# Look-ups of tiles 5 to 10 tied to the transposes, and four GpSimd memsets in front of each tile from 10 to 20

## The chip, the core and the metric

The kernel runs on one core of a Trainium2 chip. The metric is device time in microseconds (us) of one execution. The engines are called as the profile calls them: PE is TensorE (PEld its weight loads), DVE is VectorE, ACT is ScalarE, POOL is GpSimd, SP is SyncE, which here only issues transfers.

## What is computed

A recommendation tower for a batch of 1024. Each sample has 32 ids, one for each of 32 tables of 64-wide rows. Every pair of looked-up rows (496 pairs) is joined by its own 64 by 64 matrix, and the results go through three dense layers. The reference, cut to that:

```
e = jnp.stack([tbl_0[ids[:, 0]], tbl_1[ids[:, 1]], ..., tbl_31[ids[:, 31]]], axis=1)
p = emb_inputs[:, ROW]                                  # 496 pairs
q = emb_inputs[:, COL]
kp = jnp.einsum('bpj,ipj->bpi', p, kernel)
outputs = jnp.sum(kp * q, axis=-1)
h = jnp.concatenate([z, dense_ctx], axis=1)
h = jnp.maximum(h @ W_top1 + b_top1, 0.0)
h = jnp.maximum(h @ W_top2 + b_top2, 0.0)
y = h @ W_top3
```

## The kernel before

The batch is cut into 4 blocks of 256 samples, and the 32 fields into 16 tiles of 2 fields, so that 64 tiles are looked up in all. In this text "tile m" is the m-th of these 64 in the order of work: tiles 0 to 15 belong to the first block, 16 to 31 to the second. Tiles 0, 1 and 4 are made by products with a 0/1 matrix on PE; each of the other 61 is fetched by POOL with four indirect DMAs (2 fields by 2 halves of 128 samples), L420 in the code, which are called look-ups here.

The way of one tile: POOL issues its four look-ups, they land in `nat`; PE transposes them (L645) as soon as the semaphore `gathered` says that they are there, and counts up `transposed`; ACT copies the result from PSUM into `rows` (L491, L493). Only then can PE do the products of this tile with the earlier ones: pieces of 8 matmuls at L691 (or L698, L712), of which DVE multiplies each by the other field's rows (L608, L619), and which PE adds up at L725 and L731 with a selection matrix.

The order of all this is fixed when the kernel is built, by the class `Plan`: its list `PLAN.order` holds the pieces, and `before` and `behind` say at which piece the next tile is transposed. PE, ACT and DVE each run through this list in order. Nothing on PE overtakes: a transpose whose look-ups have not landed holds up every piece behind it. Tiles 0 to 15 are transposed one at a time, from tile 16 on two at a time.

POOL runs through the tiles by number. What may hold it up: `IN_STEP`, a table of tiles that wait for a count of `transposed`; for other tiles from 8 on a wait until the tile 7 numbers in front is transposed (the ring `nat` has 8 places); and pacing waits on `u_ready` and `summed` (`PLAN.in_front`), which keep look-ups from running far ahead of PE's pieces. The plan's own costs take no part in `IN_STEP`: neither `Plan` nor the order of PE, DVE, ACT and SP depends on it. SP loads the pair matrices into `k_sb` in steps that wait for `transposed`, and the dense layers' weights when the first block is done.

Of the kernel before, what the change touches and what calls it, by code (L numbers as in the profile page):

```python
# [8 lines left out]
P = 128  # L9
# [94 lines left out]
def tile_at(m):  # L104
    b, tile = divmod(m, TILES)
    return b, FRONT[tile] if b == 0 and tile < len(FRONT) else tile
# [16 lines left out]
def lane_count(m):  # L123

    return 32 * SUBS * (m // LANES + (m % LANES not in BY_PRODUCT))
# [2 lines left out]


AHEAD = 30  # L130
IN_STEP = {5: 4}


def pieces_in_front(m):
# [159 lines left out]
def tower(nc, ids, first_ids, tables, kern, dense, w1, b1, w2, b2, w3, out):  # L294
    f32, f32r, u32 = mybir.dt.float32, mybir.dt.float32r, mybir.dt.uint32
    ALU, ACT = mybir.AluOpType, mybir.ActivationFunctionType
    with ExitStack() as ctx:
        def sb(name, shape, dt=f32):
            return ctx.enter_context(nc.sbuf_tensor(name, shape, dt))
# [4 lines left out]
        def sem(name):  # L304
            return ctx.enter_context(nc.semaphore(name))
# [2 lines left out]
        rows = sb("rows", [P, TILES, BATCH])  # L308
        nat = sb("nat", [P, RING, SUBS, P])
        nat01 = sb("nat01", [P, 2, SUBS, 2, P])  # L310
        prod = sb("prod", [P, PRING, 2, 2, SIZE])

        with nc.sbuf_tensor("id_row", [1, 2 * SIZE * PRODUCTS], f32r) as id_row, nc.sbuf_tensor("one_row", [1, PART], f32r) as one_row:
# [56 lines left out]
        small_ids_in, small_table_in = sem("small_ids_in"), [sem(f"small_table_in{t}") for t in range(PRODUCTS)]  # L370
        one_line_ready, one_row_ready, ids_copied, id_row_ready, ids_spread = sem("one_line_ready"), sem("one_row_ready"), sem("ids_copied"), sem("id_row_ready"), sem("ids_spread")
        sel_zero, sel_ready = sem("sel_zero"), sem("sel_ready")
        gathered = [sem(f"gathered{s}") for s in range(LANES)]
        transposed, rows_ready, by_self_in = sem("transposed"), sem("rows_ready"), sem("by_self_in")
        k_in = [sem(f"k_in{n}") for n in range(TILES)]
# [7 lines left out]
        def nat_of(m, s):  # L383

            b, tile = tile_at(m)
            return nat01[:, b % 2, s, tile, :] if tile < 2 else nat[:, m % RING, s, :]
# [5 lines left out]
        @block.gpsimd  # L392
        def _(pool):
            nc.gpsimd.memset(ident[:], 0.0).then_inc(ident_zero, 1)
            pool.wait_ge(ident_zero, 1)
            nc.gpsimd.affine_select(out=ident[:], in_=ident[:], compare_op=ALU.not_equal, fill=1.0, base=0,
                                    pattern=[[-1, P]], channel_multiplier=1).then_inc(ident_ready, 1)
            nc.gpsimd.iota(row_number[:], [[1, CHUNKS]], base=0, channel_multiplier=CHUNKS,
                           allow_small_or_imprecise_dtypes=True).then_inc(row_number_ready, 1)
            pool.wait_ge(ids_in, 16)  # L400
            for m in range(LOOKED_UP):
                if m in BY_PRODUCT:
                    continue
                b, tile = tile_at(m)
                if m in IN_STEP:
                    pool.wait_ge(transposed, IN_STEP[m])
                elif m >= LANES:
                    pool.wait_ge(transposed, m - LANES + 1)
                if tile == 0 and b >= 2:
                    pool.wait_ge(prod_ready, AT[b - 2, None, NP - 1] + 1)  # L410
                for n in range(SUBS):
                    for h in range(2):
                        _, pieces, quads = PLAN.in_front(m, 2 * n + h)
                        if pieces:
                            pool.wait_ge(u_ready, pieces)
                        if quads:
                            pool.wait_ge(summed, quads)
                        f = 2 * tile + h
                        col = (b * SUBS + n) * FIELDS + f
                        pool.indirect_dma_start(  # L420
                            nat_of(m, n)[:, h * EMBED:(h + 1) * EMBED], None, tables[f],
                            bass.IndirectOffsetOnAxis(ids_sb[:, col:col + 1], 0)).then_inc(gathered[m % LANES], 16)
            for m in range(LOOKED_UP - LANES, LOOKED_UP):
                pool.wait_ge(gathered[m % LANES], lane_count(m))
# [428 lines left out]
```

## Time and profile before

| | us |
|---|---|
| median of 3 runs | 426.06 |
| lowest and highest run | 425.7, 427.61 |
| the profiled execution, its own time | 427.05 |
| its span (first to last instruction) | 425.3 |
| PE busy | 413.1 |
| DVE busy | 302.5 |
| ACT busy | 259.3 |
| POOL busy | 231.7 |

The span is what the trace covers; 1.75 us of the profiled execution lie outside it. Busy times of different engines overlap. POOL's busy time is nearly all look-ups.

### The profile page before, as it was taken

The numbers are of one execution on the slowest core, as the hardware profiler recorded it, in microseconds if no ns is written. First come the engines' busy times: TensorE is split into PE (matmuls) and PEld (weight loads), VectorE is DVE, ScalarE is ACT, GpSimd is POOL, SyncE is SP. The second block draws the span as 40 slices with busy tenths as digits, with TensorE's granted clock in tenths as the row PEclk, the third lists the DMA queues.
The fourth block names the chain that finished last, engine by engine and source line by source line (L and its number), as shares of the span: only waits on it lengthen the run. The fifth ranks groups of instructions, "written<-read, shape, count | busy, mean of one in ns | idle before, by whom it ended". The sixth has DMA issues, their size and how long they took to land.

```text
span 425.3 us, 10184 instructions
## 1 busy us (share of the span) xinstructions
PE 413.1 (97%) x3421; PEld 248.0 (58%) x3421; DVE 302.5 (71%) x293; ACT 259.3 (61%) x1874; POOL 231.7 (54%) x251
## 2 busy tenths in 40 slices
PE   7878999999989999999999999999999999999997
PEld 4554565666664666566666665566656665654442
DVE  6657797888885788887888888787888887850000
ACT  6457778678777677737677777466977773001122
POOL 6577777776764767666677666767667300000000
PEclk9999999999998999999999999999999999999999
DMA  6656661311191113111311122111311020000000
GB/s 173 203 159 183 193 204 34 78 27 26 25 225 19 26 23 77 26 25 24 77 27 29 23 48 53 26 24 36 65 26 29 17 50 2 2 2 0 2 0 1
DMA packets 18267, 24.31 MB, mean 57 GB/s; under 512 B 6388, under 2 KB 11768, under 8 KB 17959
## 3 DMA queue, kind: packets, MB, share of 16 engines
q1 hardware_dynamic: 10406, 15.64, 12.6%
q0 software_dynamic: 7808, 8.01, 10.3%
q8 instruction: 28, 0.46, 0.4%
q14 instruction: 25, 0.20, 0.2%
HBM read 19.44 MB, written 0.00 MB: 46 GB/s over the span
## 4 chain that ended last, share of the span: by engine, by line
PE 96%; DMA 1%; issue 1%; POOL 1%; ACT 1%; POOLq 0%
PE u_ps L691 42%; PE z_ps L725 15%; PE u_ps L712 11%; PE z_ps L731 7%; PE u_ps L772 7%; PE t_ps L645 4%; PE u_ps L792 3%; PE u_ps L698 2%; PE z_ps L667 2%; DMA nat<-tbl,ids_sb 1%; PE t_ps L667 1%; PE u_ps L634 0%; POOL nat L420 0%; PE u_ps L652 0%; PE t_ps L678 0%
## 5 line engine op out<-in xcount | busy, mean ns | idle before, releaser
L420 POOL DMA_INDIRECT nat<-tbl,ids_sb x244 | 230.5, 945 | 102.8 <-issue 48.7
L608 DVE TENSOR_TENSOR prod<-u_ps,rows 128x1024 f32<-128x1024 f32 x184 | 217.3, 1220 | 68.7 <-PE u_ps L691 68.7
L505 ACT ACTIVATE pass_prod<-pass_prod 128x64 f32<-128x64 f32 x896 | 214.3, 243 | 25.8 <-DVE pass_prod L619 25.8
L691 PE MATMUL u_ps<-rows,k_sb 64*128 64x256 f32 x1472 | 186.8, 392 | 0.0
L691 PEld LDWEIGHTS u_ps<-rows,k_sb 64*128 64x128 f32 x1472 | 135.0, 188 | 76.1 <-DVE prod L608 41.0
L505 ACT ACTIVATION_READ_ACCUMULATOR pass_prod<-pass_prod 128x1 f32 x896 | 169.4, 189 | 0.0
L619 DVE TENSOR_TENSOR pass_prod<-u_ps,nat 128x1024 f32<-128x1024 f32 x56 | 67.9, 1215 | 2.2 <-PE u_ps L712 2.2
L725 PE MATMUL z_ps<-prod,sel 128*32 128x512 f32 x512 | 68.5, 607 | 0.0
L712 PE MATMUL u_ps<-k_sb,rows 64*128 64x256 f32 x448 | 57.9, 378 | 0.6 <-ACT rows L493 0.6
L493 ACT ACTIVATE rows<-t_ps 128x512 f32<-128x512 f32 (+1 forms) x38 | 19.7, 519 | 56.6 <-PE t_ps L645 56.3
L712 PEld LDWEIGHTS u_ps<-k_sb,rows 64*128 64x128 f32 x448 | 43.1, 187 | 6.7 <-issue 1.9
L731 PE MATMUL z_ps<-prod,sel 128*32 128x256 f32 x512 | 33.9, 385 | 0.0
L645 PE MATMUL t_ps<-ident,nat 128*128 128x128 f32 x122 | 21.4, 289 | 6.8 <-DMA nat<-tbl,ids_sb 4.2
L772 PE MATMUL u_ps<-zT,rows 128*128 128x512 f32 x64 | 27.7, 594 | 0.0
L645 PEld LDWEIGHTS t_ps<-ident,nat 128*128 128x128 f32 x122 | 12.7, 141 | 19.8 <-issue 14.2
L731 PEld LDWEIGHTS z_ps<-prod,sel 128*32 128x32 f32 x512 | 13.6, 109 | 14.7 <-DVE prod L608 4.5
L772 PEld LDWEIGHTS u_ps<-zT,rows 128*128 128x128 f32 x64 | 12.1, 190 | 15.2 <-issue 15.2
L725 PEld LDWEIGHTS z_ps<-prod,sel 128*32 128x32 f32 x512 | 10.1, 108 | 17.4 <-issue 9.6
L563 ACT ACTIVATE k_sb<-u_ps,b_sb 128x512 f32<-128x512 f32 x8 | 5.5, 687 | 22.4 <-PE u_ps L772 22.4
L514 ACT ACTIVATE zT<-z_ps 128x256 f32<-128x256 f32 x4 | 1.5, 378 | 23.5 <-PE z_ps L731 23.5
L792 PE MATMUL u_ps<-k_sb,rows 128*128 128x512 f32 x32 | 13.9, 592 | 0.0
L611 DVE TENSOR_TENSOR prod<-u_ps,by_self 128x1024 f32<-128x1024 f32 x8 | 9.8, 1220 | 1.8 <-PE u_ps L698 1.8
(50 smaller groups left out, 83.3 us busy)
## 6 DMA issues: line engine op xcount, KB each, us to landing
by_self<-rows SPq DMA_DIRECT2D x32, 128.0 KB
nat<-tbl,ids_sb POOLq DMA_INDIRECT x244
k_sb<-kern SPq DMA_DIRECT2D x3, 768.0 KB
k_sb<-kern SPq DMA_DIRECT2D x2, 640.0 KB, 4.6
k_sb<-kern SPq DMA_DIRECT2D x1, 1152.0 KB, 5.2
k_sb<-kern SPq DMA_DIRECT2D x2, 512.0 KB, 4.0
rows<-w SPq DMA_DIRECT2D x1, 1024.0 KB
rows<-tbl SPq DMA_DIRECT2D x4, 224.0 KB
```

The source lines that it names most:

```text
L420: pool.indirect_dma_start(nat_of(m, n)[:, h * EMBED:(h + 1) * EMBED], None, tables[f], bass.IndirectOffsetOnAxis(ids_sb[:, col:col + 1], 0 ...
L493: nc.scalar.activation(rows[:, tile:tile + count, cols_of(b)], t_ps[:, 0:count].rearrange("p t n c -> p t (n c)"), ACT.Copy).then_inc(rows ...
L505: op = nc.scalar.activation(of, of, ACT.Copy, accum_out=z_nat[:, b % 2, s, row:row + 1])
L608: nc.vector.tensor_tensor(to, u, by.unsqueeze(1).to_broadcast([P, 2, 2, SIZE]), ALU.mult).then_inc(prod_ready, 1)
L619: nc.vector.tensor_tensor(pass_prod[:, k % CRING], u, by.to_broadcast([P, 2, 2, SIZE]), ALU.mult).then_inc(prod_ready, 1)
L645: op = nc.tensor.transpose(t_ps[:, t, s, :], nat_of(m + t, s), ident[:])
L691: op = nc.tensor.matmul(u[:, h, :], k_sb[part, k_of(d), side, :], rows[part, tile, cols_of(b)], start=True, stop=True)
L712: op = nc.tensor.matmul(u_ps[:, n % URING, h, t, :], rows[part, first + t, at:at + P], k_sb[part, k].rearrange("p s n -> p (s n)"), start= ...
L725: op = nc.tensor.matmul(z_ps[32 * k:32 * k + 32, :, :], sel[:, 30 - 2 * slot:62 - 2 * slot], prod[:, (a + k // 2) % PRING, k % 2], start=s ...
L731: op = nc.tensor.matmul(z_ps[32 * k:32 * k + 32, 0, :], sel[:, 30 - row:62 - row], prod[:, (a + k // 2) % PRING, k % 2, side], start=slot ...
L772: op = nc.tensor.matmul(h_ps(n), w1_sb[:, r * (HID1 // P) + m, :], zT[:, r, cols], start=r == 0, stop=r == ZROWS - 1)
L792: op = nc.tensor.matmul(h_ps(8 + n), w2_sb[:, g * (HID2 // P) + m, :], h1T(g, cols), start=g == 0, stop=g == HID1 // P - 1)
```

## The change

`IN_STEP` gets five more entries: tile 6 waits until 6 tiles are transposed (that is, until tile 5 is), and so on up to tile 10, which waits for tile 9. For tile 5 nothing changes. In front of each tile from 10 to 20, POOL runs four memsets over a new tensor `zeros` (128 by 128, f32), and waits for each to be done before the next instruction. Nobody reads `zeros`.

```diff
 AHEAD = 30
-IN_STEP = {5: 4}
+IN_STEP = {5: 4, 6: 6, 7: 7, 8: 8, 9: 9, 10: 10}
+PAUSED, PAUSE = range(10, 21), 4
...
+        zeros = sb("zeros", [P, P])
...
+        zeros_there = sem("zeros_there")
...
                 b, tile = tile_at(m)
+                if m in PAUSED:
+                    for n in range(PAUSE):
+                        nc.gpsimd.memset(zeros[:], 0.0).then_inc(zeros_there, 1)
+                        pool.wait_ge(zeros_there, (m - PAUSED[0]) * PAUSE + n + 1)
                 if m in IN_STEP:
                     pool.wait_ge(transposed, IN_STEP[m])
```

The instructions of PE, DVE, ACT and SP stand in the same order as before; only POOL's row changes. At tiles 6 and 7 (tables 12 and 13, then 4 and 5) POOL's row was this before:

```order
L420 DMA nat<-tbl_12,ids_sb 128x64
L420 DMA nat<-tbl_13,ids_sb 128x64
L420 DMA nat<-tbl_12,ids_sb 128x64
L420 DMA nat<-tbl_13,ids_sb 128x64
L420 DMA nat<-tbl_4,ids_sb 128x64
L420 DMA nat<-tbl_5,ids_sb 128x64 [waits u_ready]
```

And it is this now (seven lines further down in the file):

```order
L427 DMA nat<-tbl_12,ids_sb 128x64 [waits transposed]
L427 DMA nat<-tbl_13,ids_sb 128x64
L427 DMA nat<-tbl_12,ids_sb 128x64
L427 DMA nat<-tbl_13,ids_sb 128x64
L427 DMA nat<-tbl_4,ids_sb 128x64 [waits transposed]
L427 DMA nat<-tbl_5,ids_sb 128x64 [waits u_ready]
```

The first look-up of tile 6 and of tile 7 had no wait, and now each has one on `transposed`. At tiles 10 and 11 (tables 20 and 9, then 22 and 23) POOL's row was this before:

```order
L420 DMA nat<-tbl_20,ids_sb 128x64 [waits u_ready,transposed]
L420 DMA nat<-tbl_9,ids_sb 128x64 [waits summed,u_ready]
L420 DMA nat<-tbl_20,ids_sb 128x64 [waits summed,u_ready]
L420 DMA nat<-tbl_9,ids_sb 128x64 [waits summed,u_ready]
L420 DMA nat<-tbl_22,ids_sb 128x64 [waits summed,u_ready,transposed]
L420 DMA nat<-tbl_23,ids_sb 128x64 [waits summed,u_ready]
```

And it is this now:

```order
L410 MEMSET zeros 128x128
L410 MEMSET zeros 128x128 [waits zeros_there] x3
L427 DMA nat<-tbl_20,ids_sb 128x64 [waits u_ready,transposed,zeros_there]
L427 DMA nat<-tbl_9,ids_sb 128x64 [waits summed,u_ready]
L427 DMA nat<-tbl_20,ids_sb 128x64 [waits summed,u_ready]
L427 DMA nat<-tbl_9,ids_sb 128x64 [waits summed,u_ready]
L410 MEMSET zeros 128x128
L410 MEMSET zeros 128x128 [waits zeros_there] x3
L427 DMA nat<-tbl_22,ids_sb 128x64 [waits u_ready,summed,transposed,zeros_there]
L427 DMA nat<-tbl_23,ids_sb 128x64 [waits summed,u_ready]
```

Four memsets stand in front of each tile, in a chain of waits on themselves, and ahead of the wait on `transposed`. Of tile 10 that wait has become a stricter one (9 transposed before means 10 now); that of tile 11 is as before.

## Rows read from the trace of the kernel before

**Rows 1.** The page: span, and the engines' busy time (share of the span).

```profile
span 425.3 us, 10184 instructions
PE 413.1 (97%) x3421; PEld 248.0 (58%) x3421; DVE 302.5 (71%) x293; ACT 259.3 (61%) x1874; POOL 231.7 (54%) x251
```

**Rows 2.** PE's waits: line, waited for, us in total, times, longest.

```profile
PE t_ps L645 <- DMA nat<-tbl,ids_sb: 4.2, 2, 2.6
PE t_ps L645 <- issue: 1.9, 1, 1.9
```

**Rows 3.** Timeline of PE: start, us, line, out<-in, count [idle before <-releaser].

```profile
16.15 0.41 PE L645 MATMUL t_ps<-ident,nat 128*128 128x128 f32 x2 [0.57 <-ACT rows L493]
23.04 0.44 PE L645 MATMUL t_ps<-ident,nat 128*128 128x128 f32 x2
28.87 0.44 PE L645 MATMUL t_ps<-ident,nat 128*128 128x128 f32 x2 [2.61 <-DMA nat<-tbl,ids_sb]
33.69 0.44 PE L645 MATMUL t_ps<-ident,nat 128*128 128x128 f32 x2 [1.59 <-DMA nat<-tbl,ids_sb]
40.77 0.44 PE L645 MATMUL t_ps<-ident,nat 128*128 128x128 f32 x2
45.29 0.44 PE L645 MATMUL t_ps<-ident,nat 128*128 128x128 f32 x2
50.51 0.44 PE L645 MATMUL t_ps<-ident,nat 128*128 128x128 f32 x2
...
106.40 0.66 PE L645 MATMUL t_ps<-ident,nat 128*128 128x128 f32 x4
115.30 0.66 PE L645 MATMUL t_ps<-ident,nat 128*128 128x128 f32 x4
...
123.60 2.00 PE L691 MATMUL u_ps<-rows,k_sb 64*128 64x256 f32 x16
128.39 0.63 PE L645 MATMUL t_ps<-ident,nat 128*128 128x128 f32 x4 [1.93 <-issue]
128.95 1.36 PE L725 MATMUL z_ps<-prod,sel 128*32 128x512 f32 x8
130.25 3.34 PE L691 MATMUL u_ps<-rows,k_sb 64*128 64x256 f32 x16
...
134.38 1.06 PE L725 MATMUL z_ps<-prod,sel 128*32 128x512 f32 x8
```

**Rows 4.** Timeline of POOL, same columns: memsets at the start, and some look-ups.

```profile
0.74 0.20 POOL L394 MEMSET ident<- 128x128 f32 x1 [0.29 <-POOLq L809]
1.19 0.64 POOL L396 TENSOR_SCALAR_AFFINE_SELECT ident<-ident 128x128 f32<-128x128 f32 x1 [0.24 <-POOL ident L394]
...
16.83 0.94 POOL L420 DMA_INDIRECT nat<-tbl,ids_sb  x1 [3.73 <-PE t_ps L645]
...
21.83 0.95 POOL L420 DMA_INDIRECT nat<-tbl,ids_sb  x1 [0.30 <-issue]
...
25.57 0.94 POOL L420 DMA_INDIRECT nat<-tbl,ids_sb  x1 [0.30 <-issue]
...
45.55 0.94 POOL L420 DMA_INDIRECT nat<-tbl,ids_sb  x1 [0.30 <-PE u_ps L691]
...
111.59 0.94 POOL L420 DMA_INDIRECT nat<-tbl,ids_sb  x1 [0.30 <-issue]
...
118.79 0.94 POOL L420 DMA_INDIRECT nat<-tbl,ids_sb  x1 [0.95 <-PE u_ps L691]
...
181.13 0.95 POOL L420 DMA_INDIRECT nat<-tbl,ids_sb  x1 [0.31 <-PE u_ps L691]
```

**Rows 5.** The chain that ended last, in order of time: start, us, what.

```profile
25.57 3.25 DMA nat<-tbl,ids_sb
...
30.57 3.08 DMA nat<-tbl,ids_sb
```

**Rows 6.** Stretches of PE: us, busy (count), granted clock, DMA share, GB/s.

```profile
26.50:27.50 1.00, 0.00 (x0) 1.00 0.90 342
...
117.00:127.00 10.00, 9.46 (x96) 1.00 0.97 235
...
129.00:130.00 1.00, 1.00 (x9) 0.79 0.07 14
130.00:131.00 1.00, 1.00 (x8) 0.50 0.10 18
...
133.00:134.00 1.00, 1.00 (x12) 1.00 0.00 0
```

**Rows 7.** PE's transposes later on, from its timeline.

```profile
183.85 0.66 PE L645 MATMUL t_ps<-ident,nat 128*128 128x128 f32 x4
```

## The prediction

> **What bounds the kernel now.** The page comes first: PE is busy in 413.1 of 425.3 us, 97%, and no other engine in more than 71% [rows 1]. So time is lost only where PE stands still or runs slowly, and anything that makes PE wait adds to the end, since its order is fixed and there is almost no gap to make up in. PE's table of waits is read next: its largest entry is the look-ups' landing, 4.2 us in two waits, and a third wait of 1.9 us at the same line [rows 2]. The timeline of PE gives the places: in front of the transposes of tile 6 at 28.87 (2.61 us), of tile 7 at 33.69 (1.59 us), and of tiles 24 and 25 at 128.39 (1.93 us) [rows 3]. The first two are put down to look-ups; the third is put down to no engine, but it is the same line, and in the 10 us ahead of it the DMA engines were full, 0.97 busy at 235 GB/s [rows 6], so I read it as look-ups that landed late behind other transfers. So POOL already limits PE early on, although it is busy in only 54% of the span. The timeline of POOL shows why: from 16.83 on the look-ups start every 1.25 us without a break, 5.0 us for a tile (21.83 to 25.57 for the four of tile 6, 3.75 from first to last), and from the last of tile 10 at 45.55 to the last of tile 23 at 111.59 it takes 66.0 us for 13 tiles, 5.1 each [rows 4]. PE meanwhile goes from the transposes of tile 10 at 50.51 to those of tile 22 at 115.30 in 64.8 us [rows 3]. POOL and PE run at almost the same pace here, with POOL just in front: what is added to POOL in this stretch has hardly any cover.
>
> The slack of a tile can be worked out. From the last look-up's start to its landing the chain has 3.25 us for tile 6 and 3.08 for tile 7, under the load of the pair matrices' transfers [rows 5]; to PE's start it is 3.3 and 3.1, and I take 3.2. Tile 10's last look-up at 45.55 would so allow a transpose at 48.75, and PE came at 50.51: slack 1.8 us.
>
> **The waits in step (tiles 6 to 10).** When a wait on a transpose is the one that counts, POOL's next look-up starts 0.7 us after that transpose starts: 16.15 to 16.83 for tile 5 [rows 3, 4]. So a tile that waits for the one in front costs 0.7 + 3.75 + 3.2 = 7.65 us from transpose to transpose, a closed circle of POOL, DMA and PE. PE's own work between transposes is 7.08 us from tile 7 to tile 8, 4.52 from 8 to 9 and 5.22 from 9 to 10 [rows 3], always less, so the circle decides. Tile 5 stays at 23.04; five circles later the transpose of tile 10 starts at 23.04 + 5 x 7.65 = 61.3, against 50.51: **+10.8 us**. Ends: the landing took at most 3.3 in the waits for tiles 6 and 7; at its shortest it is no more than the 2.7 us from 181.13 to the transpose at 183.85, which did not have to wait [rows 4, 7]. By 2.7 the circle is 7.15 and the term 8.3; by 3.3 it is 11.3. A gain is excluded, as the wait can only hold look-ups back. I take 3.2, for the transfers that load the DMA engines now lie in the same stretch, tied to the same transposes. Nothing but look-ups is queued behind the waiting instruction on POOL, and only PE's transposes wait for these.
>
> **The memsets (tiles 10 to 20).** Eleven times four. Those in front of tile 10 run while POOL would wait for the transpose of tile 9 anyway (from its last look-up about 4 us), so they cost nothing up to that. The other ten groups lie straight in POOL's run. The trace has one memset of the same shape: it starts at 0.74, shows 0.20 us, and the instruction that waits for it starts at 1.19 [rows 4]. In a chain of waits each memset so takes 0.45 us, and a group 4 x 0.45 = 1.8 us beside the 1.25 of the look-up in front. Ends: 0.20 each if the waits cost nothing, 0.8 a group; and 1.25 each, the spacing of POOL's look-ups, 5.0 a group. I take 1.8, because the row at 0.74 is the same instruction with the same kind of wait behind it.
>
> A rule of the Trainium skill bears on which of the two numbers to take: Perfetto Trace Analysis, section GPSIMD Engine Instruction, says to time GpSimd instructions by the distance of their starts and not by the span that is reported. By the reported 0.20 a group would be 0.8 us and the total 447, by the distance 0.45 it is 1.8 and 457.
>
> From tile 10's last look-up, 3.2 us ahead of its transpose, to that of tile 23 POOL now needs 13 x 5.0 + 10 x 1.8 = 83.0 us. The landing falls out, since it stands at both ends. PE's own 64.8 us for the same stretch is far less, so the transposes of tiles 22 and 23 come 83.0 us after tile 10's: **+18.2 us** (ends 8.2 and 50.2). The pacing waits do not add: the last look-up of tile 23 started at 111.59, without waiting, 5.2 us after the transposes of tile 20 at 106.40 [rows 3, 4]; now it starts about 7 us after them.
>
> **PE's clock.** After the wait at 128.39 the granted clock read 0.79 and then 0.50 (the lower of the two levels, 1.2 of 2.4 GHz) and was back at 133 [rows 6]. It cost 3.34 us for 2.00 and 1.36 for 1.06, together 1.6 us [rows 3]. After the waits of 2.61 and 1.59 us it did not fall (1.00 at 26.5) [rows 6]. In the changed kernel PE will wait some 4.4 us for tile 6 and about as long for tile 7, so I expect falls. Most are hidden, because PE then waits for the next tile anyway; between tiles 7 and 8 PE's 7.08 us fill the circle's 7.65 but for 0.6, so 1.6 more push tile 8 back by **+1.0 us**. Ends: nothing, and three such pushes uncovered, 4.9.
>
> **The rest of the run.** Behind tile 23 no memsets stand. Before, tile 25's look-ups were held by the pacing, 0.95 us at 118.79 [rows 4], which follows PE's pieces and moves with them; so does the wait at 128.39. From there on PE had no more waits of this kind, so nothing is won back: the shift stays to the end.
>
> **Sum.** 10.8 + 18.2 + 1.0 = 30.0 us on the profiled execution's 427.05 (span 425.3): **457 us**. That execution stands 1.0 us above the median of the runs shown, within their spread.
>
> **The rivals.**
> 1. *Cheap memsets.* If a group costs 0.8 us, the second term is 8.2 and the time 447; if POOL hides them altogether, it is 0.2 and 439. For it speaks the row's 0.20, against it that the next instruction came only after 0.45. Chance 0.10.
> 2. *Dear memsets.* If each needs the 1.25 us of a look-up, a group is 5.0, the term 50.2 and the time 489. For it: POOL's look-ups never come closer than that; against it: the memset at 0.74 did. Chance 0.06.
> 3. *PE at half clock all through.* If each wait lets the clock fall and it stays down, PE's work grows by 3.34/2.00 = 1.67. PE's own work from 23.04 to 115.30 is 92.3 - 4.2 = 88.1 us [rows 2, 3]; times 1.67 it is 147, tile 22 comes at 170 and not 115.30, +55: 482 us. Against it: in busy work the clock came back within 4 us [rows 6]. Chance 0.06. The Trainium skill's TensorE: Matmul & The Clock Gate, section HAM oscillation, tells of such a kernel, where a DMA wait in each tile made the clock fall each time.
> 4. *The waits in step are met already.* If `transposed` were always there when POOL comes, only the memsets would count, about 18: 445. Against it: tile 6's first look-up started at 21.83, before tile 5's transpose at 23.04. Chance 0.03.
> 5. *Not slower.* The one place where holding look-ups back could help is 128.39: tiles 24 and 25 land late there, and the wait and the slow clock after it cost 1.93 + 1.6 = 3.5 us. If the shifted look-ups missed the transfers that they met there, and the shift before it were covered, the time would be 423.5. It decides only if the shift reaching tile 22 is under 3.5 us, that is, if the slack takes nearly all; tile 10's slack is 1.8 us, and its last look-up comes 12.5 us later. Chance 0.03.
>
> **The numbers.** The forecast, both terms at about their size (a group of memsets at 1.2 to 2.8 us, 450 to 468), has the remaining 0.72. The range 445 to 470 holds it, rival 4, and the dearer half of rival 1, and leaves out the rest of that and rivals 2, 3 and 5, under 0.2 together. Half a per cent, 2.1 us, is about what a measurement of this kernel can tell from no change: slower by more 0.97, within 0.02, faster by more 0.01.
>
> **What would show it.** POOL's first look-up of tiles 6 to 10 should each show a wait on PE's L645, transposes of tiles 5 to 10 should lie some 7.6 us apart, with PE waiting about 4 us for tiles 6 and 7; the memsets should start some 0.45 us apart; tile 10 should be transposed near 62 and tile 22 near 145; and from there to the end PE should take as long as before (310 us). The likeliest error is the price of a memset, which enters forty times; next, a landing time that is not 3.2; and a clock that falls where PE has no wait left to hide it.

## The result, and the profile after

The changed kernel takes 449.75 us (median of 9 runs, 448.82 to 452.32), the kernel before 425.88 us (10 runs): ratio 1.0563, 95% interval 1.0539 to 1.0587. It is 23.9 us slower, where 31 above that median (457) were forecast. The profiled execution has a span of 447.5 us, 22.2 more than before. The page's first part and PE's waits, to be held beside [rows 1, 2]:

```profile
span 447.5 us, 10238 instructions
PE 418.6 (94%) x3421; PEld 251.1 (56%) x3421; DVE 302.6 (68%) x293; ACT 259.2 (58%) x1874; POOL 240.8 (54%) x295
```

```profile
PE t_ps L652 <- DMA nat<-tbl,ids_sb: 15.4, 8, 3.7
PE t_ps L652 <- issue: 7.4, 4, 3.9
```

PE's waits for look-ups have gone from 4.2 us in two to 15.4 in eight, and those put down to "issue" at the same line from 1.9 to 7.4. Together that is 16.7 us; PE's busy time has grown by 5.5, with the same instructions. Idle time and slow work make up the 22.2.

The transposes in PE's timeline (L652 now), tiles 5 to 10, then tile 22 and tile 24, to be held beside [rows 3]:

```profile
23.04 0.44 PE L652 MATMUL t_ps<-ident,nat 128*128 128x128 f32 x2
...
30.00 0.44 PE L652 MATMUL t_ps<-ident,nat 128*128 128x128 f32 x2 [3.73 <-DMA nat<-tbl,ids_sb]
...
36.88 0.44 PE L652 MATMUL t_ps<-ident,nat 128*128 128x128 f32 x2 [1.96 <-DMA nat<-tbl,ids_sb]
...
47.04 0.44 PE L652 MATMUL t_ps<-ident,nat 128*128 128x128 f32 x2 [1.38 <-DMA nat<-tbl,ids_sb]
...
53.95 0.44 PE L652 MATMUL t_ps<-ident,nat 128*128 128x128 f32 x2 [2.33 <-DMA nat<-tbl,ids_sb]
...
61.42 0.44 PE L652 MATMUL t_ps<-ident,nat 128*128 128x128 f32 x2 [0.55 <-DMA nat<-tbl,ids_sb]
...
139.54 0.63 PE L652 MATMUL t_ps<-ident,nat 128*128 128x128 f32 x4 [1.12 <-issue]
...
152.28 0.63 PE L652 MATMUL t_ps<-ident,nat 128*128 128x128 f32 x4 [1.60 <-issue]
```

The shift of a tile is its start now less its start in [rows 3]: 1.1 us at tile 6, 10.9 at tile 10 (61.42 for 50.51), 24.2 at tile 22 (139.54 for 115.30), 23.9 at tile 24, 22.2 at the end. So all of it comes in two stretches, tiles 6 to 10 (+10.9) and tiles 10 to 22 (+13.3), and 2.0 are given back behind tile 22.

POOL's timeline at tiles 7, 8, 10, 11 and 23, beside [rows 4]:

```profile
30.71 0.94 POOL L427 DMA_INDIRECT nat<-tbl,ids_sb  x1 [2.28 <-PE t_ps L652]
...
34.46 0.94 POOL L427 DMA_INDIRECT nat<-tbl,ids_sb  x1 [0.31 <-issue]
37.59 0.94 POOL L427 DMA_INDIRECT nat<-tbl,ids_sb  x1 [2.19 <-PE t_ps L652]
...
41.34 0.94 POOL L427 DMA_INDIRECT nat<-tbl,ids_sb  x1 [0.30 <-issue]
...
51.49 0.94 POOL L427 DMA_INDIRECT nat<-tbl,ids_sb  x1 [0.30 <-issue]
52.42 1.01 POOL L410 MEMSET zeros<- 128x128 f32 x4
55.16 0.95 POOL L427 DMA_INDIRECT nat<-tbl,ids_sb  x1 [1.72 <-issue]
...
58.90 0.94 POOL L427 DMA_INDIRECT nat<-tbl,ids_sb  x1 [0.30 <-issue]
59.83 1.01 POOL L410 MEMSET zeros<- 128x128 f32 x4
61.45 0.95 POOL L427 DMA_INDIRECT nat<-tbl,ids_sb  x1 [0.60 <-POOL zeros L410]
...
136.94 0.94 POOL L427 DMA_INDIRECT nat<-tbl,ids_sb  x1 [0.30 <-issue]
```

The first look-ups of tiles 7 and 8 are released by PE's transposes, 0.7 us after these start (30.00 to 30.71, 36.88 to 37.59): the closed circle. The wait that the code otherwise has for tile m (from 8 on) asks for m - 7 transposed tiles, that is, for tile m - 8: tile 10 waited for 3 transposed tiles before (not for 9) and waits for 10 now, so the entries of tiles 8 to 10 cut POOL's lead from eight tiles to one. A group of four memsets takes 1.01 us from the first's start to the last's end, and the step from the look-up in front (58.90) to the one behind (61.45) is 2.55 us for 1.25 without memsets: a group costs **1.30 us**. From the last look-up of tile 10 (58.90) to that of tile 23 (136.94) POOL takes 78.0 us.

The granted clock around two of PE's waits (stretch, PE busy, clock, DMA share, GB/s), first tile 7's at 35 to 37, then tile 24's at 151 to 152:

```profile
37.00:38.00 1.00, 1.00 (x6) 0.75 0.00 0
38.00:39.00 1.00, 1.00 (x8) 0.50 0.00 0
39.00:40.00 1.00, 1.00 (x8) 0.50 0.62 183
40.00:41.00 1.00, 1.00 (x8) 0.54 0.81 225
41.00:42.00 1.00, 1.00 (x10) 1.00 0.74 184
...
152.00:153.00 1.00, 0.72 (x8) 1.00 0.16 23
153.00:154.00 1.00, 1.00 (x10) 1.00 0.06 10
```

Behind tile 7 the clock falls to the lower level and is back at 41, as it did behind tile 24 before [rows 6]. Behind tile 24 it now stays at the upper level.

### The profile page after: what moved, and what is told of

It reads as the page before. It is cut to its first block, busy times and chain, and to the rows that moved or that the text cites. A ratio compares the mean times of both kernels' runs of the same rounds, so it can differ in the third digit from the quotient of the medians.

```text
span 447.5 us, 10238 instructions
## 1 busy us (share of the span) xinstructions
PE 418.6 (94%) x3421; PEld 251.1 (56%) x3421; DVE 302.6 (68%) x293; ACT 259.2 (58%) x1874; POOL 240.8 (54%) x295
## 4 chain that ended last, share of the span: by engine, by line
PE 83%; POOL 6%; issue 5%; DMA 4%; ACT 0%; POOLq 0%
PE u_ps L698 36%; PE z_ps L732 13%; PE u_ps L719 9%; PE z_ps L738 7%; PE u_ps L779 6%; POOL nat L427 6%; PE t_ps L652 4%; DMA nat<-tbl,ids_sb 4%; PE u_ps L799 3%; PE u_ps L705 2%; PE t_ps L674 1%; PE z_ps L674 1%; PE u_ps L641 0%; PE u_ps L659 0%; PE t_ps L685 0%
## 5 line engine op out<-in xcount | busy, mean ns | idle before, releaser
L615 DVE TENSOR_TENSOR prod<-u_ps,rows 128x1024 f32<-128x1024 f32 x184 | 217.4, 1220 | 89.1 <-PE u_ps L698 89.1
L698 PE MATMUL u_ps<-rows,k_sb 64*128 64x256 f32 x1472 | 189.7, 397 | 0.0
L698 PEld LDWEIGHTS u_ps<-rows,k_sb 64*128 64x128 f32 x1472 | 136.7, 190 | 76.9 <-DVE prod L615 38.9
L719 PE MATMUL u_ps<-k_sb,rows 64*128 64x256 f32 x448 | 59.1, 383 | 0.6 <-ACT rows L500 0.6
L719 PEld LDWEIGHTS u_ps<-k_sb,rows 64*128 64x128 f32 x448 | 44.1, 191 | 7.0 <-issue 1.9
L652 PE MATMUL t_ps<-ident,nat 128*128 128x128 f32 x122 | 21.6, 292 | 23.5 <-DMA nat<-tbl,ids_sb 15.4
L652 PEld LDWEIGHTS t_ps<-ident,nat 128*128 128x128 f32 x122 | 12.9, 142 | 37.1 <-DMA nat<-tbl,ids_sb 19.6
L732 PEld LDWEIGHTS z_ps<-prod,sel 128*32 128x32 f32 x512 | 10.2, 109 | 18.2 <-DVE prod L615 9.4
```

The lines of the kernel that those rows point to most:

```text
L615: nc.vector.tensor_tensor(to, u, by.unsqueeze(1).to_broadcast([P, 2, 2, SIZE]), ALU.mult).then_inc(prod_ready, 1)
L652: op = nc.tensor.transpose(t_ps[:, t, s, :], nat_of(m + t, s), ident[:])
L698: op = nc.tensor.matmul(u[:, h, :], k_sb[part, k_of(d), side, :], rows[part, tile, cols_of(b)], start=True, stop=True)
L719: op = nc.tensor.matmul(u_ps[:, n % URING, h, t, :], rows[part, first + t, at:at + P], k_sb[part, k].rearrange("p s n -> p (s n)"), start= ...
L732: op = nc.tensor.matmul(z_ps[32 * k:32 * k + 32, :, :], sel[:, 30 - 2 * slot:62 - 2 * slot], prod[:, (a + k // 2) % PRING, k % 2], start=s ...
```

## The experiments

All are compared with the kernel before on the same chip: 425.88 us for the first four, 426.43 us for the others. The theory is that of the prediction with the sizes that the trace has now shown: up to tile 10 a closed circle of POOL, landing and PE; from there POOL at 5.0 us a tile and 1.30 a group of memsets.

**The waits in step alone.** The edit to the changed kernel:

```diff
-PAUSED, PAUSE = range(10, 21), 4
+PAUSED, PAUSE = range(0), 4
```

> The waits in step for tiles 6 to 10 alone, without the memsets. Theory (a closed circle of POOL, landing and PE up to tile 10, and behind it POOL at 5.0 us a tile): tile 10 is transposed at about 61.4, as in the changed kernel; its last look-up starts at 58.9, that of tile 23 65.0 later at 123.9, and with 2.5 us of landing the transposes of tile 22 start at 126.4, 11.1 later than before, so about 437 us, or 1.6 less if the slow clock behind tile 24's wait does not come back. Rival (the look-ups run far enough ahead that the waits in step are made up for by tile 22, and the memsets alone cost the time): 426 to 428 us.

Measured: 436.57 us, ratio 1.0293 (1.0232 to 1.0354). The rival is out: nothing made up for the late start. PE's timeline at tiles 5, 10, 22 and 24:

```profile
23.70 0.44 PE L652 MATMUL t_ps<-ident,nat 128*128 128x128 f32 x2
...
60.54 0.44 PE L652 MATMUL t_ps<-ident,nat 128*128 128x128 f32 x2 [1.66 <-DMA nat<-tbl,ids_sb]
...
125.82 0.66 PE L652 MATMUL t_ps<-ident,nat 128*128 128x128 f32 x4
139.12 0.63 PE L652 MATMUL t_ps<-ident,nat 128*128 128x128 f32 x4 [2.14 <-issue]
```

From tile 10 to tile 22 it takes 65.3 us for 64.8 before: without memsets POOL keeps up, and the shift of tile 10 is carried on to the end.

**The memsets alone.**

```diff
-IN_STEP = {5: 4, 6: 6, 7: 7, 8: 8, 9: 9, 10: 10}
+IN_STEP = {5: 4}
```

> The memsets alone, without the five waits in step. Theory (1.30 us more per group, nothing covers it but the slack of about 2.5 us that a tile has when it lands in 2.5): tile 9's last look-up starts at 40.6 as before, eleven groups and 14 tiles later that of tile 23 at 40.6 + 14 x 5.0 + 11 x 1.3 = 124.9, the transposes of tile 22 at 127.4, 12.1 later than before, so about 438 us. Together with the run of the steps alone the two parts then add up to about the whole change, 24. Rival (the memsets cost only because the steps left POOL without slack): 426 to 430 us.

Measured: 437.33 us, ratio 1.0274 (1.0233 to 1.0316). The memsets cost time without the steps as well. The two parts alone add 10.7 and 11.5 us, 22.2 of the whole change's 23.9: nearly the sum. The rest of 1.7 is less than the interval of the steps alone (2.6 us to either side), so that it is there at all is not shown. It would fit the slack of POOL in front of PE, which the memsets alone can use up (eleven groups by 1.30 are 14.3), while with the steps it is gone: in this trace tile 10 is transposed 27.1 us behind tile 5 (23.79 to 50.89), before 27.5, so the group in front of it costs nothing there.

**Eight memsets for four.**

```diff
-PAUSED, PAUSE = range(10, 21), 4
+PAUSED, PAUSE = range(10, 21), 8
```

> The changed kernel with eight memsets for four in each group. Theory (each memset in its chain of waits costs about 0.27 us of POOL, and POOL sets the pace from tile 10 to 22): ten groups by 4 x 0.27 = 10.7 us more than the changed kernel, about 460 us; the group in front of tile 10 stays hidden. Rival (what a group costs is a change between look-ups and memsets, paid once): as the changed kernel, 450 us. By 0.45 us for each memset, as the prediction had it: 18 more, 468 us.

Measured: 460.13 us, ratio 1.0814 (1.0786 to 1.0842), 10.4 above the changed kernel. POOL's timeline in front of tile 11:

```profile
58.91 0.94 POOL L427 DMA_INDIRECT nat<-tbl,ids_sb  x1 [0.30 <-issue]
59.85 2.05 POOL L410 MEMSET zeros<- 128x128 f32 x8
62.51 0.95 POOL L427 DMA_INDIRECT nat<-tbl,ids_sb  x1 [0.61 <-POOL zeros L410]
```

The step is 3.60 us for 2.55 with four, so each further memset costs 0.26 us, and ten groups of four more 10.5: what was measured. What a group costs once is 1.30 - 4 x 0.26 = 0.26 us, so most of the price is by the memset, and only 0.26 of it by the change from look-ups to memsets; and POOL's time goes to the end one for one.

**Memsets of one column.**

```diff
-                        nc.gpsimd.memset(zeros[:], 0.0).then_inc(zeros_there, 1)
+                        nc.gpsimd.memset(zeros[:, 0:1], 0.0).then_inc(zeros_there, 1)
```

> The changed kernel with memsets over one column of zeros for 128 columns. Theory (a memset's price is its own run, 0.20 us by the trace, of which a one-column one at the start shows 0.10): 0.1 us less for each of forty, about 4 us less than the changed kernel, 446 us. Rival (the price is the handing on from one to the next through the semaphore): no change, 450 us.

Measured: 446.25 us, ratio 1.0477 (1.0447 to 1.0507), 3.5 below the changed kernel's median. POOL's timeline at the same place:

```profile
59.35 0.94 POOL L427 DMA_INDIRECT nat<-tbl,ids_sb  x1 [0.30 <-issue]
60.28 0.59 POOL L410 MEMSET zeros<- 128x1 f32 x4
61.58 0.94 POOL L427 DMA_INDIRECT nat<-tbl,ids_sb  x1 [0.71 <-POOL zeros L410]
```

The step is 2.23 us for 2.55, 0.08 less for each memset, ten groups 3.2. So of the 0.26 us of a memset about a third goes with its columns; the larger part stays with a memset that writes next to nothing.

**No wait in step at all, the opposite of the change.** The edit to the kernel before:

```diff
-IN_STEP = {5: 4}
+IN_STEP = {}
```

> The opposite of the change: the kernel before without the one wait in step that it had (tile 5 for four transposes). Theory (PE waits early on because POOL starts the look-ups late, so holding back only costs): tile 5's look-ups start at 13.4 for 16.8, the waits of 2.6 and 1.6 us in front of tiles 6 and 7 go, and the kernel takes about 4 us less than before, 422. Rival (held look-ups leave the DMA engines to the tables and pair matrices that PE needs first, and what is won at tiles 6 and 7 is lost there): 425 to 429 us.

Measured: 424.71 us, ratio 0.9958 (0.9936 to 0.998): 1.7 us less, under half of what the theory gave. Four of its 12 runs took 422.4 to 423.4 us, about as the theory had it, and the other eight 424.3 to 425.5; the profiled one is of the eight. PE's timeline at tiles 6 and 7, and the DMA load in between:

```profile
26.64 0.44 PE L645 MATMUL t_ps<-ident,nat 128*128 128x128 f32 x2 [0.29 <-DMA nat<-tbl,ids_sb]
...
32.23 0.44 PE L645 MATMUL t_ps<-ident,nat 128*128 128x128 f32 x2 [2.37 <-DMA nat<-tbl,ids_sb]
```

```profile
29.00:30.00 1.00, 0.86 (x9) 1.00 0.98 391
30.00:31.00 1.00, 0.00 (x0) 1.00 0.57 185
```

Tile 6's wait is gone, tile 7's has grown from 1.59 to 2.37: its last look-up started at 27.12, 3.5 us earlier than before, and took 5.1 us to PE's transpose, past a stretch in which other transfers filled the DMA engines. So both seem to have a part: holding back costs, and the place to which a look-up is moved may be a bad one.

**Wider pacing.** The kernel before, with another constant in POOL's pacing (`Plan.in_front`) only:

```diff
-AHEAD = 30
+AHEAD, FURTHER = 30, 42
...
-        due = first + (last - first) / (4 * (LOOKED_UP - TILES)) * (4 * (m - TILES) - AHEAD + part)
+        due = first + (last - first) / (4 * (LOOKED_UP - TILES)) * (4 * (m - TILES) - FURTHER + part)
```

> The kernel before with POOL's pacing wider: look-ups may run 42 ahead of PE's pieces for 30, and nothing else changes. Theory (the wait at 128.39 and the slow clock behind it come from look-ups that start late and land behind the dense weights): they start up to 2 us earlier, the wait of 1.9 and the 1.6 of slow clock go, 422 to 424 us. Rival (they land late because of the dense weights' transfer, whenever they start within 2 us): 426 us.

Measured: 424.99 us, ratio 0.9974 (0.9959 to 0.999): 1.4 us less, between the two. The wait of tile 24 is 1.11 us for 1.93. Tile 25's last look-up started 5.1 us behind the transposes of tile 22 for 7.2 before (115.98 to 121.09, 115.30 to 122.53), and took 7.2 us to PE's transposes for 5.9: of the head start of 2.1 us 0.8 reached PE, and the rest went into a longer landing, as the rival has it. The 1.6 us of slow clock are gone in this trace, but most runs of the kernel before did not have them either (see the clock, below).

**Both of these.** The two edits together.

> Both of these together, the kernel before without the wait of tile 5 and with the pacing at 42. Theory: the two gains add, 418 to 420 us, faster than both kernels. Rival (earlier look-ups collide with other transfers at both places): 425 us or more.

Measured: 421.93 us, ratio 0.9913 (0.9882 to 0.9944). It is faster than both kernels, by 4.5 us against the one before, though a little short of what the theory gave. The two alone gained 1.7 and 1.4, 3.1 in sum; that lies in the interval of the two together (2.4 to 5.0). PE's remaining waits for look-ups are 2.1 us in two and 1.0 at tile 24:

```profile
PE t_ps L645 <- DMA nat<-tbl,ids_sb: 2.1, 2, 1.6
...
PE t_ps L645 <- issue: 1.0, 1, 1.0
```

**The changed kernel without the wait of tile 8.**

```diff
-IN_STEP = {5: 4, 6: 6, 7: 7, 8: 8, 9: 9, 10: 10}
+IN_STEP = {5: 4, 6: 6, 7: 7, 9: 9, 10: 10}
```

> The changed kernel without the wait in step of tile 8, whose look-ups took 5.7 us to land in its trace, behind pair matrices, and made PE wait 1.4 us. Theory (one circle of five is opened, and the next four stay): tile 8's look-ups start right behind tile 7's, PE comes to tile 8 at its own pace, 1.4 us earlier, and all behind it moves with it: 448.4 us. Rival (the memsets' stage sets the end whenever tile 10 comes): 449.8 us.

Measured: 448.54 us, ratio 1.0524 (1.0496 to 1.0552). The interval overlaps with the changed kernel's, so the times alone do not tell the two apart; the trace does. PE's timeline from tile 7 to tile 8:

```profile
37.58 0.44 PE L652 MATMUL t_ps<-ident,nat 128*128 128x128 f32 x2 [2.20 <-DMA nat<-tbl,ids_sb]
37.95 2.79 PE L698 MATMUL u_ps<-rows,k_sb 64*128 64x256 f32 x16
40.66 1.92 PE L732 MATMUL z_ps<-prod,sel 128*32 128x512 f32 x8
...
46.30 0.44 PE L652 MATMUL t_ps<-ident,nat 128*128 128x128 f32 x2
```

Tile 8 comes without a wait, 8.72 us behind tile 7: PE's own 7.08 and 1.64 of slow clock (2.79 for 2.00 and 1.92 for 1.06). With the circle closed it was 10.16. From tile 5 to tile 22 this kernel takes 115.0 us (23.75 to 138.70) and the changed one 116.5, so what is won at tile 8 is kept. How much there is to win differs from one execution to the next: with the circle closed PE waited 0.25 us for tile 8 with the steps alone, 0.97 with eight memsets, 1.38 in the changed kernel and 2.20 with one-column ones.

## Why the prediction was right, and which of its terms were off

**What bounds the kernel.** Shown. With the steps alone and the memsets alone each costing over 10 us, and four memsets more costing 10.4, POOL's pace up to tile 22 goes to the end. From tile 10's last look-up to tile 23's POOL takes 64.9 us with no memsets (the steps alone), 74.8 with one-column ones, 78.0 with four and 88.5 with eight; PE takes 65.3, 74.9, 78.1 and 89.1 from tile 10's transpose to tile 22's.

**The waits in step.** Forecast +10.8, measured 10.9 at tile 10, and 10.7 us by the run of the steps alone. That the size is right is luck: the landing of 3.2 was taken for all five circles, and none of the five came between the ends of 2.7 and 3.3 that the term had. Four of them landed in 2.4 to 2.5 us (27.49 to 30.00, 34.46 to 36.88, 51.49 to 53.95, 58.90 to 61.42), below the lower end, and tile 8 took 5.7 (41.34 to 47.04), far above the upper one. The circles were 6.96, 6.88, 10.16, 6.91 and 7.47 us, 38.4 in sum, and five by 7.65 are 38.3. At tile 8 the circle put its look-ups into the pair matrices' transfers, whose stretch reads so:

```profile
43.00:44.00 1.00, 1.00 (x12) 1.00 1.02 389
44.00:45.00 1.00, 1.00 (x12) 1.00 0.78 305
```

That these transfers delayed them is read from the coincidence; no run moved the transfers alone. Tile 10's look-ups also started 1.2 us and not 0.7 behind tile 9's transpose (53.95 to 55.16), and so they did with eight memsets and with one-column ones, while with the steps alone it was 0.7 (53.60 to 54.31); the group in front of tile 10 was hidden but for that half microsecond, whose cause stays open.

**The memsets.** This is the term that was mis-sized. +18.2 was forecast and 13.3 came, because a group costs 1.30 us and not 1.8: memset to memset is 0.26 us, and the 0.45 at the start of the program, taken for each of the four, was the distance from a memset to an instruction of another kind, which a group has once. A group by the reported 0.20 would have been 0.8, as far below the 1.30 as 1.8 is above it. The Trainium skill's rule of timing by starts (Perfetto Trace Analysis, section GPSIMD Engine Instruction) agrees with the runs where the two instructions are of the same kind: 0.26 us by distance in a chain whose rows show 0.20. The mechanism held: 13 x 5.0 + 10 x 1.30 = 78.0 us for POOL, which took 78.0 (58.90 to 136.94), and PE's transposes of tiles 10 and 22 lie 78.1 apart (61.42 to 139.54).

**The clock.** It fell behind the waits of tiles 6 and 7 as forecast. The wait for tile 7 itself was 1.96 us and not some 4.4: the circle was 0.8 shorter than forecast, and PE's own work from tile 6 to tile 7, at the lower level for the most part, took 4.92 us (6.88 less the wait) for 3.23 before, which is 1.7 more. The push of +1.0 at tile 8 did not show by itself, since tile 8's landing came later still; with the circle open it shows in full, 1.64. Not foreseen: behind tile 24 the clock did not fall again, so from tile 22 to the end the run took 308.0 us for 310.0. That gives back 1.6 of the 2.0. It is not shown to be a gain of the change: with the steps alone and with no wait at all in step PE waited 2.1 and 2.3 us there, and in neither trace did the granted clock leave 1.00 behind that wait. Most runs of the kernel before did not have that fall either: the mean granted clock of a whole run, 0.996 in the profiled execution, is on record for 31 more runs of it, taken along with the experiments, and reads 0.999 or 1.000 in 19 of them and 0.992 to 0.996 in 12. So the forecast started from an execution with a fall that a median run does not have. The profiled execution of the kernel before stands 1.2 us above its median and that of the changed one 0.5 below, which is why the medians lie 23.9 apart and the spans 22.2.

**The sum.** 10.9 + 13.3 - 2.0 = 22.2 us of span, against 30.0 forecast: 4.9 of the difference is the memsets' price, 2.0 the end, and 0.9 the waits and the clock push taken together. The time lies in the range of 445 to 470, but a group of 1.30 us is at the lowest edge of the 1.2 to 2.8 that the forecast named, and 449.75 is nearer to the 447 of the cheap memsets than to 457: which way it goes and what sets the pace were forecast, the price of a memset was not.

**The rivals.** The memsets came out half-way between the cheap ones (0.8 a group) and the forecast (1.8), far from the dear ones (5.0). Half clock all through is out: from 50 to 150 us the mean granted clock was 0.97, and POOL set the pace; the clock fell behind the waits for tiles 6, 7, 9 and 16 and came back each time. That the waits are met already is out, since each of tiles 6 to 10 but the last shows its wait on PE. Not slower is out; but late landings where other transfers filled the DMA engines, which its mechanism goes by, were seen twice, at tile 8 here and at tile 7 with no wait in step.

## What to carry to other kernels

An engine that is busy for half the span can still set the pace of a stage: compare its time from one tile to the next with that of the engine which waits for it, in that stage, before anything is put into its queue. Where a wait ties a fetch to the work on the fetch in front, the period is the whole circle (release, issue, landing, work), and its price is the circle less what the engine needs by itself. Price a small instruction in a chain by the distance to the next of its own kind, add once what the change to another kind costs, and ask of every shifted transfer what it will share the DMA engines with.

## What the runs showed of the hardware

- A chained GpSimd memset of 128 by 128 f32 costs 0.26 us, of 128 by 1 about 0.18, and a group 0.26 us more, once; the first memset started right at the end of the look-up in front (59.83, where the look-up's row ends at 59.84), without the 0.30 us that lie between two look-ups.
- A GpSimd look-up's landing, from its start to PE's transpose, was 2.4 to 2.5 us with the DMA engines little loaded (0.05 to 0.36 busy at tiles 6, 7, 9 and 10 of the changed kernel) and, where PE waited for it, 4.6 to 5.7 us past a microsecond with a DMA share of 0.95 to 1.03 (tile 8 with the circle closed, in four traces, and tile 7 with no wait in step).
- PE's granted clock fell behind waits of 1.93, 1.96, 2.33 and 3.73 us, and did not behind waits of 2.61, 2.14, 2.28 and 1.60 us: the length of the last wait alone did not decide it. After the fall at 129 in the kernel before it was back at 133; with the memsets alone it fell within a wait of 3.15 us in front of tile 16, read 0.50 from 94 to 100 and was back at 101.
